# Softmax division moved from the probabilities to the selected heads, in a fused attention and expert kernel

## The edit

The exponentials are written by ScalarE, one third at a time, straight into pr, the operand of the transposes, without being divided. The functions denominators (VectorE) and multiply (GpSimd) are gone. For each product of the values with the exponentials, attend makes a second product with 32 columns of ones in the place of the values, which puts the sum of the exponentials beside each output in PSUM. The function select inverts these sums (4 x 96 elements on each partition), multiplies the outputs by them into o_div, and selects from there. The PSUM banks are given back to attend when o_div is written and no longer when the selection is done.

```diff
 def exps(n):
-    act.wait_ge(S["shifted"], THIRDS * (n + 1))
-    s.activation(lg[:, n % 2], lg[:, n % 2], ACT.Exp).then_inc(S["expd"], 1)
+    reach(act, S["pr_tr"], 2 * (n - 1))
+    for t, w in enumerate(WIDTHS):
+        act.wait_ge(S["shifted"], THIRDS * n + t + 1)
+        s.activation(pr[:, n % 2, t, :, 0:w], third(lg, n, t), ACT.Exp).then_inc(S["expd"], 1)
...
-def denominators(n):
-    b = n % 2
-    dve.wait_ge(S["expd"], n + 1)
-    for t in range(THIRDS):
-        ch.ends(e.reduce_sum(sm[:, b, t], third(lg, n, t), AX.X))
-    ch.settled()
-    e.reciprocal(rs[:, b], sm[:, b]).then_inc(S["recip"], 1)
...
-def multiply(n):
-    pool.wait_ge(S["recip"], n + 1)
-    reach(pool, S["pr_tr"], 2 * (n - 1))
-    for t, w in enumerate(WIDTHS):
-        g.tensor_tensor(pr[:, n % 2, t, :, 0:w], third(lg, n, t),
-                        rs[:, n % 2, t].unsqueeze(2).broadcast_to([P, QUAD, w]), ALU.mult)\
-            .then_inc(S["probs"], 1)
...
 def select(n):
...
+    banks = ps[:, 4:6, :].rearrange("p e (a x) -> p (e a) x", a=2)
     odd = o_odd[:, n % 2].rearrange("p (b q) -> p b q", b=QUAD)
+    div = o_div[:, n % 2].rearrange("p b (a q) -> p b a q", a=2)
     reach(dve, S["o_put"], 2 * (n - 1))
-    ch.ends(e.tensor_scalar(odd, o2[:, :, 1, :], parity[:, 1:2], vcols[:, 10 + k:11 + k],
+    ch.ends(e.reciprocal(o_div[:, n % 2], banks[:, :, 2 * SEQ:4 * SEQ]))
+    ch.settled()
+    e.tensor_tensor(o_div[:, n % 2], banks[:, :, 0:2 * SEQ], o_div[:, n % 2], ALU.mult)\
+        .then_inc(S["av_read"], 1)
+    dve.wait_ge(S["av_read"], n + 1)
+    ch.ends(e.tensor_scalar(odd, div[:, :, 1, :], parity[:, 1:2], vcols[:, 10 + k:11 + k],
                             ALU.mult, ALU.add))
...
 def attend(n):
...
-    reach(pe, S["o_put"], 2 * n)
+    reach(pe, S["av_read"], n)
     for c in range(2):
         for r in range(4):
             for b in range(2):
                 keys = slice(KPAD * b, KPAD * b + SEQ)
...
+                t_.matmul(ps[two, 4 + b, 256 * c:256 * c + 2 * SEQ],
+                          v[keys, 2 * g + c, P * k + 32 * r:P * k + 32 * (r + 1)], heads,
+                          start=True, stop=True)
+                last = t_.matmul(ps[two, 4 + b, 256 * c + 2 * SEQ:256 * c + 4 * SEQ], ones_f[keys], heads,
+                                 start=True, stop=True)
```

More of the change, by code:

```diff
@@ L130, in program @@
         mx = sb("mx", [P, 2, THIRDS, QUAD])
-        sm = sb("sm", [P, 2, THIRDS, QUAD])
-        rs = sb("rs", [P, 2, THIRDS, QUAD])
+        ones_f = sb("ones_f", [P, 32])
         bq4 = sb("bq4", [P, KD])
@@ L188, in program @@
             o_odd = sb_middle("o_odd", [P, 2, QUAD * SEQ])
+            o_div = sb_middle("o_div", [P, 2, QUAD, 2 * SEQ])
             lg = sb_middle("lg", [P, 2, ROW])
@@ L212, in program @@
             "ve_ready", "rstd_ready", "xn_ready", "xn_tr", "xn_put", "proj", "q_put", "k_put", "v_mm", "v_put",
-            "scores", "logits", "shifted", "expd", "recip", "probs", "pr_tr", "pt_put", "av", "o_put",
+            "scores", "logits", "shifted", "expd", "ones_set", "pr_tr", "pt_put", "av", "av_read", "o_put",
             "wo_mm", "hb_ready", "h_new", "xf_ready", "xf_kept", "xf_tr", "xf_put", "rt_mm", "rt_read", "rt_lg", "rt_exp",
@@ L342, in _ @@
             g.memset(half[:], -0.5).then_inc(S["pool_set"], 1)
+            g.memset(ones_f[:], 1.0).then_inc(S["ones_set"], 1)
             g.memset(one8[:], 1.0).then_inc(S["fill_set"], 1)
@@ L443, in _ @@
                 for u in range(UNITS):
-                    multiply(UNITS * i + u)
                     if after and u == 0:
@@ L772, in shift @@
                 b = n % 2
-                reach(dve, S["probs"], THIRDS * (n - 1))
+                reach(dve, S["expd"], THIRDS * (n - 1))
                 dve.wait_ge(S["scores"], n + 1)
@@ L801, in select @@
                 reach(dve, S["wo_mm"], R_TILES * (i - 1))
-                o2 = ps[:, 4:6, :].rearrange("p e (a x) -> p (e a) x", a=2)[:, :, 0:2 * SEQ]\
-                    .rearrange("p b (a q) -> p b a q", a=2)
+                banks = ps[:, 4:6, :].rearrange("p e (a x) -> p (e a) x", a=2)
                 odd = o_odd[:, n % 2].rearrange("p (b q) -> p b q", b=QUAD)
+                div = o_div[:, n % 2].rearrange("p b (a q) -> p b a q", a=2)
                 reach(dve, S["o_put"], 2 * (n - 1))
-                ch.ends(e.tensor_scalar(odd, o2[:, :, 1, :], parity[:, 1:2], vcols[:, 10 + k:11 + k],
+                ch.ends(e.reciprocal(o_div[:, n % 2], banks[:, :, 2 * SEQ:4 * SEQ]))
[4 more added lines that the diff above has]
+                ch.ends(e.tensor_scalar(odd, div[:, :, 1, :], parity[:, 1:2], vcols[:, 10 + k:11 + k],
                                         ALU.mult, ALU.add))
@@ L812, in select @@
                     e.scalar_tensor_tensor(
-                        dst.rearrange("p (b q) -> p b q", b=QUAD), o2[:, :, 0, at_q:at_q + n_q], parity[:, 0:1],
+                        dst.rearrange("p (b q) -> p b q", b=QUAD), div[:, :, 0, at_q:at_q + n_q], parity[:, 0:1],
                         odd[:, :, at_q:at_q + n_q], ALU.mult, ALU.add).then_inc(S["o_put"], 1)
@@ L898, in _ @@
                         head_normalise(i + 1)
-                    denominators(n)
                     if before and u == 2:
@@ L1239, in transpose_probs @@
             def transpose_probs(n):
-                pe.wait_ge(S["probs"], THIRDS * (n + 1))
+                pe.wait_ge(S["expd"], THIRDS * (n + 1))
                 for c in range(2):
@@ L1256, in attend @@
                     pe.wait_ge(S["v_put"], 2 * (i + 1))
-                reach(pe, S["o_put"], 2 * n)
+                pe.wait_ge(S["ones_set"], 1)
+                reach(pe, S["av_read"], n)
                 for c in range(2):
@@ L1261, in attend @@
                             keys = slice(KPAD * b, KPAD * b + SEQ)
[L1262 to L1265, removed]
+                            two = slice(32 * r, 32 * (r + 1))
+                            heads = p_t[keys, n % 2, c, :].rearrange("p (t j q) -> p j t q", t=THIRDS, j=HALF)\
+                                [:, 2 * r:2 * r + 2]
+                            t_.matmul(ps[two, 4 + b, 256 * c:256 * c + 2 * SEQ],
[3 more added lines that the diff above has]
+                                             start=True, stop=True)
                 last.then_inc(S["av"], 1)
```

## What the kernel has to compute

```python
causal = pos[None, :] <= pos[:, None]
masked = jnp.where(causal[None], key_scores[:, None, :], -jnp.inf)
_, top_k_idx = jax.lax.top_k(masked, k_val)
top_k_idx = jnp.minimum(top_k_idx, pos[None, :, None])
...
logits = jnp.einsum('bhtd,bhtkd->bhtk', q, sparse_k) * scale
probs = jax.nn.softmax(logits, axis=-1)
out = jnp.einsum('bhtk,bhtkd->bhtd', probs, sparse_v)
```

## Baseline

| | |
|---|---|
| time, median of 3 (lowest, highest) | 549.42 us (544.74, 549.57) |
| profiled execution: its time, its span | 545.39 us, 543.4 us |
| TensorE matmul busy | 482.7 us (89%) |
| VectorE busy | 312.2 us (57%) |
| ScalarE busy | 154.2 us (28%) |
| GpSimd busy | 269.2 us (50%) |

### One profiled run, no edit

One profiled execution on the slowest core, in us unless ns is written; L12 is line 12 of the kernel. 1 busy time (PEld: TensorE's weight loads), 2 busy tenths in 40 slices (PEclk: granted clock), 3 DMA queues, 4 the chain that ended last, 5 costly groups with the idle time before them and its releaser, 6 DMA issues.

```text
span 543.4 us, 11284 instructions
## 1 busy us (share of the span) xinstructions
PE 482.7 (89%) x3338; PEld 419.9 (77%) x3339; DVE 312.2 (57%) x779; ACT 154.2 (28%) x338; POOL 269.2 (50%) x279
## 2 busy tenths in 40 slices
PE   3679899998897978989799999999999999999980
PEld 3549768867766866669698999899999999999980
DVE  5676467675686384657546555455555555555582
ACT  0110332131331111223332333333333333333320
POOL 2234321360343113247889899896798334000772
PEclk9995777785796785779989999999999999999995
DMA  8855000000001001433236455564554412111343
GB/s 257 276 194 201 1 2 0 4 30 0 1 2 39 1 2 39 144 120 115 98 98 221 159 179 188 185 210 126 160 204 157 155 40 51 41 41 39 109 135 116
DMA packets 33148, 56.21 MB, mean 103 GB/s; under 512 B 4384, under 2 KB 24352, under 8 KB 33120
## 3 DMA queue, kind: packets, MB, share of 16 engines
q0 software_dynamic: 9664, 33.82, 18.9%
q1 hardware_dynamic: 17536, 17.37, 10.0%
q10 hardware_dynamic: 5920, 4.65, 2.9%
HBM read 41.41 MB, written 14.42 MB: 103 GB/s over the span
## 4 chain that ended last, share of the span: by engine, by line
PE 43%; POOL 8%; issue 5%; DMA 2%; DVE 1%; POOLq 0%; ACT 0%; DVEq 0%
PE ps L1349 35%; PE ps L1378 5%; POOL rows L475 4%; POOL raw L501 4%; PE ps L1340 1%; DMA raw<-ys,slot_i 1%; DMA rows<-xf,slot_i 0%; DMA xs<-rows 0%; DMA ys<-y 0%; PE ps L1198 0%; DVE h L1039 0%; POOLq L90 0%; PE ps L1219 0%; DVE bn L743 0%; PE ps L1210 0%
## 5 line engine op out<-in xcount | busy, mean ns | idle before, releaser
L1349 PE MATMUL ps<-ring,h_hi 128*128 (+1 forms) x672 | 131.8, 289 | 0.9 <-issue 0.9
L1349 PE MATMUL ps<-ring,x_hi 128*128 (+1 forms) x344 | 122.1, 416 | 2.5 <-issue 2.5
L1349 PEld LDWEIGHTS ps<-ring,h_hi 128*128 128x128 f32 x672 | 107.5, 191 | 1.1 <-issue 1.1
L371 POOL TENSOR_TENSOR ring<-raw,ring 128x1024 fp32r<-128x1024 f32 x40 | 95.7, 2392 | 3.0
L1349 PE MATMUL ps<-ring,h_lo 128*128 (+1 forms) x336 | 95.3, 284 | 0.0
L1349 PEld LDWEIGHTS ps<-ring,x_hi 128*128 128x128 f32 x344 | 67.0, 195 | 16.7 <-issue 2.7
L631 ACT CAST h_hi<-ps 128x512 fp32r<-128x512 f32 x84 | 45.2, 590 | 120.8 <-PE ps L1378 120.8
L1002 DVE TENSOR_TENSOR hp<-ps,b1s 128x512 f32<-128x512 f32 x86 | 58.8, 690 | 32.4 <-ACT hg L640 19.9
L1349 PE MATMUL ps<-ring,x_lo 128*128 (+1 forms) x172 | 69.6, 404 | 0.0
L1234 PE MATMUL ps<-k_t,qx 128*128 128x16 f32 (+2 forms) x384 | 59.8, 318 | 5.3 <-DVE qx L765 5.3
L1349 PEld LDWEIGHTS ps<-ring,h_lo 128*128 128x128 f32 x336 | 64.3, 191 | 0.0
(11 more groups left out here) (136 smaller groups left out, 610.6 us busy)
## 6 DMA issues: line engine op xcount, KB each, us to landing
raw<-in_exp_w POOLq DMA_DIRECT2D x16, 1024.0 KB, 6.1
raw<-in_shared_w POOLq DMA_DIRECT2D x4, 1024.0 KB, 5.9
b1s<-in_exp_b POOLq DMA_DIRECT2D x8, 512.0 KB, 6.6
rows<-xf_s ACTq DMA_DIRECT2D x1, 3968.0 KB, 14.0
xs<-rows SPq DMA_DIRECT2D x31, 128.0 KB, 2.1
ys<-y SPq DMA_DIRECT2D x31, 128.0 KB, 1.7
px<-in_patches SPq DMA_DIRECT2D x4, 384.0 KB, 6.3
own<-xf SPq DMA_DIRECT2D x4, 384.0 KB, 2.6
```

What stands on the lines that cost most here:

```text
L371: g.tensor_tensor(dst(SPLIT), piece, dst(0).bitcast(F32), ALU.subtract).then_inc(S["w_lo"], 1)
L1349: ins = t_.matmul(dst, x_part[:, k, :], w_part, start=(k, c) == (0, 0), stop=(k, c) == (chunks - 1, 2))
```

## Measured

Slower: a run takes 4.3% more time than it did.

The changed kernel takes 570.91 us (median; 570.01 to 576.18), the kernel before 549.32 us (544.74 to 549.57): a ratio of 1.0434, 95% interval 1.0349 to 1.0518, slower. The profiled execution took 570.01 us. A ratio with an interval is taken over the fast executions and not from two medians, so it can differ from their quotient, which is 1.039 here.

The account below looks back on a forecast made before the run. The prediction took TensorE to wait in attention for the p_t copy, in a loop through VectorE. An exposed loop gains 2.1 + 0.56 = 2.7 us a unit; partly hidden, 24 us in all, giving 573 us, 558 to 590.

Parts of the forecast that it names:

- The price of the reciprocal: In select on VectorE, a reciprocal of 384 elements was estimated at 2.4 us by extrapolation from 12 and 3 elements.
- The product: In select on VectorE, the product of 384 elements was priced like the 128x384 addition from PSUM, 0.56 us.
- The sum: Over the attention rounds, about 6 us for each of three and 6 for the last, 24 us in all.
- a delay that reaches the end: The routed experts start after the last attention round, so the 24 us of delay carries through to the end.
- The way in which it shows: Longer selects lengthen TensorE's loop through VectorE to the p_t copy and delay the query spread; exposed, 2.7 us a unit.
- The first way: attend(n) waits for put(n), behind exps(n+1), shift(n+1) and select(n-1); 16.7 us of weight-load waits for p_t before.
- the added products: On TensorE, 16 more matmuls in each attend, about as long again as the old ones' 0.56 us.
- What was taken away: Sums (0.67 us) and short reciprocal (0.23) leave VectorE, the multiply (1.11) leaves GpSimd, whose part is mostly ahead of need.

## Afterwards

### Why the prediction came out

**The main cause.** The change is slower because it puts a 384-element reciprocal of 2.55 us on VectorE in each of 16 units, at a place where TensorE waits for what VectorE does next. With that one operation replaced by one of the same shape at 0.55 us, the changed kernel took 550.9 us (543.4 to 552.4) beside 545.1 for the kernel before, 1.011 times as long by the medians instead of 1.039. With the reciprocal alone added to the kernel before, its result read by nobody, that took 564.9 us beside 545.1, a ratio of 1.039 where the whole change has 1.043. With only the products with ones added to the kernel before, it took 556.2 us, a ratio of 1.0145 (1.003 to 1.026).

What TensorE did from the first attend to the first scatter, in windows of whole microseconds (us):

| | stretch | TensorE busy | idle | granted clock |
|---|---|---|---|---|
| kernel before | 179.0 | 154.8 | 24.2 | 0.74 |
| with the reciprocal alone | 195.0 | 159.0 | 36.0 | 0.74 |
| with the products alone | 186.0 | 163.9 | 22.1 | 0.77 |
| changed kernel | 206.0 | 174.0 | 32.0 | 0.74 |
| with a constant for the reciprocal | 185.0 | 162.5 | 22.5 | 0.78 |

**The price of the reciprocal** was the step on which all hung, and it held. The prediction extrapolated it from two short reciprocals of the trace before, 228 ns for 12 elements and 176 for 3, to 2.4 us; it measured 2.55. The product was priced at 0.56 us and took 557 ns. The trace has the reciprocal at 4.6 times the 553 ns of a multiply-add of that shape. The Trainium skill says in VectorE: DVE Perf Modes, section "First, the fixed hardware budget", that the reciprocal is an iterative divide with a repeat count of 8. That it is dear agrees with this; the count itself no run here shows.

**The sum.** The prediction counted about 6 us for each of the four rounds, 24 in all, and a delay that reaches the end. The rounds grew by 6.9, 5.5, 8.3 and 6.4 us, 27.1 at the first scatter; 24.5 were left at the first gather of the expert rows. The time was 570.9 us where 573 was forecast. That the two lie so close is in part luck: the 6 us a round were set down without a working, and what they are made of is different, as the next paragraphs say. The expert stage gave 2.5 us back, and not through the reciprocal or the products: from the first scatter to the first gather it is 266.6 to 267.2 us in the three kernels that divide the probabilities, also with either of these two added, and 263.4 to 264.1 in the four that don't. Which part of the change does it stays open.

**The way in which it shows** was only partly right. The prediction had TensorE waiting for the copy to p_t, which stands behind the next exponentials on ScalarE, these behind the shift on VectorE, and that behind select, which holds the reciprocal; and it named the spreading of the next round's queries, also behind select. It set a 16.7 us wait for p_t beside 2.3 us for the spread queries, but the first was of weight loads, which overlap the matmuls; the matmuls' own wait for p_t was 9.5 us in that stretch (60 to 216 us). The first way is real: with the copy ahead of the exponentials, and nothing else changed, the wait of attend for p_t fell from 14.9 to 3.8 us and the ratio to the kernel before from 1.043 to 1.031. But it carries less than half of the loss. With the spread ahead of select as well, the ratio was 1.028 (1.021 to 1.034), the same within its interval: in its traced execution, the quickest of five, no wait for the spread queries was left, but attend waited 11.8 us for select to read its PSUM banks. The prediction named no such third way. Behind one slow operation there were three followers, and clearing two let the third one wait.

**The term that was mis-sized** is TensorE's own work. The prediction gave the added products 0.56 us a unit and counted the rest as waits. They take 0.70 (attend from 0.56 to 1.26 us), 11.2 us over 16 units; added alone they lengthened the stretch by 6.2. And the waits grew little: of 27 us only 7.8 are idle time of TensorE, 19.2 are busy time. Beside the products it is the scores that took longer: 384 unchanged matmuls went from 59.8 to 69.3 us. This too goes with the reciprocal: between the changed kernel and the one with a constant in its place, which have the same matmuls, 9.6 us are idle time and 11.4 are matmuls that took longer, at a granted clock of 0.74 instead of 0.78. Against the kernel before the clock does not account for it as an average, for it is 0.74 in both. But of the twelve groups of 24 scores at the same places in both timelines, which take 2.8 to 2.9 us at the full clock, seven took 3.9 us or more after the change and four before. Why the lower level fell there was not isolated. With the reciprocal alone added to the kernel before, 11.8 of 16 us were idle time. In the sum the slower matmuls came in unseen, within what had been set down as exposed reciprocal.

**What was taken away** paid little: the multiply on GpSimd had cost TensorE one wait of 2.2 us before, and the 0.90 us of sums and short reciprocal on VectorE are less than half of what the long reciprocal added.

### What to carry to other kernels

Moving a division behind a product can make it larger: 12 reciprocals on each partition became 384, because the sums came out once for every column of the output. Price the new shape by the slope between two sizes of the same operation in the trace, and then ask which engine stands behind it in order. Here three waits followed one operation: two reorderings brought the ratio only from 1.043 to 1.028, as another wait grew each time, while a cheap operation in its place took most of the loss away.

### What the runs showed of the hardware

The reciprocal's cost is close to linear in these three sizes: (228 - 176) / 9 = 5.8 ns an element from 3 to 12, and (2553 - 228) / 372 = 6.25 ns from 12 to 384, against 557 ns for a whole product of 384.

An idle time of TensorE can come with slower work behind it. The 24 matmuls of the scores at the start of a round, before, after 1.29 us of idle:

```profile
164.71 3.38 PE L1234 MATMUL ps<-k_t,qx 128*128 128x16 f32 x24 [1.29 <-DVE qx L765]
```

and after, behind 2.84 us:

```profile
183.62 5.36 PE L1222 MATMUL ps<-k_t,qx 128*128 128x16 f32 x24 [2.84 <-DVE qx L758]
```

The granted clock in these two stretches was 0.83 (164.7 to 168.1 us) and 0.50 (183.6 to 189.0 us): the second ran wholly at the lower level, 1.2 GHz, the first mostly at 2.4. So 1.55 us more idle time came with 1.98 us more for the same work. The Trainium skill says in TensorE: Matmul & The Clock Gate, section "What's actually happening", that the slow level is the default and that activity releases it. The lower level behind the longer idle time agrees with that. But the wait just ahead is not the whole of it: in the kernel before the same 24 matmuls also took 5.33 us with no wait ahead of them, in a stretch (170 to 180 us) with a granted clock of 0.50:

```profile
174.80 5.33 PE L1234 MATMUL ps<-k_t,qx 128*128 128x16 f32 x24
```
